# Reordering the front of a fused decoder kernel: state-space links, context normalization and head rows

## The diff under test

The list is rewritten, and some steps are split so that their parts can stand in different places: `cT` (transpose of the raw context) out of `context`, `taps` (the convolution on VectorE) out of `in`, `dt_log` (the softplus on ScalarE) out of `dt`, `shift` and `out_w` out of `ctx_rows`, `state` (the matmuls) out of `back`, `add` (the residual) out of `result`. In the front, the `dt` link stands between the taps, `cum` behind the two gate projections, context rows 0 and 1 behind `cum`, and context rows 2 and 3 behind `decay`; in the list, batch 1's `front` comes behind the query normalization and its `decay`, `state` and `back` in the loop. `in`, `out`, `gain` and `latent` of batch 1 move to later iterations. Context head rows of tiles 2 and 3 are copied from VectorE's banks rather than ScalarE's. Three waits are added where a buffer is shared (the context tile with `xdt`, the context rows with `yg`).

```diff
-        ORDER = [("turn0", b, 0) for b in range(B)] + [("ctx_var", b, 0) for b in range(B)] + [("in", 0, c) for c in (2, 3, 4, 5)] + [("dt", 0, 0)]
-        ORDER += [("ctx_rows", b, 0) for b in range(B)] + [("silu", 0, c) for c in (2, 3, 4, 5)] + [("in", 0, 0), ("in", 0, 1), ("exp_table", 0, 0), ("da", 0, 0)]
-        ORDER += [("context", 0, 0), ("cum", 0, 0), ("context", 1, 0), ("front", 0, 0), ("grow", 0, 0), ("context", 2, 0), ("context", 3, 0), ("decay", 0, 0)]
-        ORDER += [("in", 1, 2)] + each("head", 0, 0) + [("back", 0, 0), ("in", 1, 3)] + each("turn", 0, 0) + [("out", 0, 0), ("gain", 0, 0)] + each("sum", 0, 0)
-        ORDER += each("root", 0, 0) + [("value", 0, c) for c in range(4)] + [("rows2", 0, 0), ("latent", 0, 0)]
-        ORDER += each("head", 2, 0) + each("sum", 2, 0) + each("root", 2, 0) + each("head", 1, 0) + [("front", 1, 0), ("grow", 1, 0)] + each("norm", 2, 0)
-        ORDER += each("turn", 2, 0) + each("sum", 1, 0) + each("root", 1, 0) + each("turn", 1, 0) + [("decay", 1, 0), ("back", 1, 0)]
-
-        FIRST = {0: [("out", 1, 0), ("gain", 1, 0)], 2: [("latent", 1, 0)], 4: [("back", 2, 0)], 6: [("rows2", 2, 0)], 8: [("latent", 2, 0)],
-                 10: [("out", 3, 0), ("gain", 3, 0)], 16: [("latent", 3, 0)]}
-        LAST = {0: [("in", 1, 4)] + each("head", 0, 1), 1: [("in", 1, 5), ("rows2", 1, 0)] + each("value", 1, 0),
...
+        ORDER = [("turn0", b, 0) for b in range(B)] + [("out_w", 0, 0)] + [("ctx_var", b, 0) for b in range(3)]
+        ORDER += [("in", 0, 2), ("taps", 0, 2), ("in", 0, 3), ("taps", 0, 3), ("dt", 0, 0), ("in", 0, 4), ("taps", 0, 4), ("dt_log", 0, 0), ("da", 0, 0)]
+        ORDER += [("in", 0, 5), ("taps", 0, 5)] + [("silu", 0, c) for c in (2, 3, 4, 5)] + [("in", 0, 0), ("in", 0, 1), ("exp_table", 0, 0), ("cum", 0, 0)]
+        ORDER += [("cT", 0, 0), ("cT", 1, 0), ("ctx_rows", 0, 0), ("ctx_rows", 1, 0), ("front", 0, 0), ("grow", 0, 0), ("context", 0, 0), ("context", 1, 0)]
+        ORDER += [("cT", 2, 0), ("cT", 3, 0), ("ctx_var", 3, 0), ("head", 0, 0), ("decay", 0, 0), ("state", 0, 0), ("ctx_rows", 2, 0), ("ctx_rows", 3, 0)]
+        ORDER += [("context", 2, 0), ("context", 3, 0), ("in", 1, 2), ("back", 0, 0), ("taps", 1, 2), ("head", 0, 1), ("out", 0, 0)]
+        ORDER += each("turn", 0, 0) + [("gain", 0, 0)] + each("sum", 0, 0) + each("root", 0, 0)
+        ORDER += [("value", 0, 0), ("value", 0, 1), ("rows2", 0, 0), ("latent", 0, 0), ("shift", 0, 0)]
+        ORDER += each("head", 2, 0) + each("sum", 2, 0) + each("root", 2, 0) + each("head", 1, 0) + [("norm", 2, 0)] + each("sum", 1, 0) + [("norm", 2, 1)]
+        ORDER += each("root", 1, 0) + [("value", 0, c) for c in (2, 3, 4)] + [("front", 1, 0), ("value", 0, 5)] + each("turn", 2, 0) + each("turn", 1, 0)
+
+        FIRST = {0: each("head", 0, 1) + [("in", 1, 3), ("taps", 1, 3), ("grow", 1, 0), ("decay", 1, 0)], 2: [("state", 1, 0), ("back", 1, 0)],
+                 9: [("out", 2, 0), ("gain", 2, 0)], 10: [("latent", 2, 0)], 11: [("out", 3, 0), ("gain", 3, 0)], 12: each("norm", 2, 2), 16: [("latent", 3, 0)], 18: each("norm", 2, 3)}
+        LAST = {0: [("in", 1, 4), ("taps", 1, 4)], 1: each("value", 1, 0),
+                2: each("turn", 0, 1) + each("sum", 0, 1) + [("in", 1, 5), ("taps", 1, 5), ("out", 1, 0), ("gain", 1, 0)],
...
+        def by_vec(s, tile):
+
+            return s != 0 or tile in (2, 3)
...
@@ in the list walked by VectorE
+                    if b < 2:
+                        vec.wait_ge(act_full, for_act.number[("cT", 2 * b + 1)] + 1)
+                        vec.wait_ge(ln_rows, norm_count(1, 2 * b + 1))
                     vec.tensor_tensor(xdt[:, 2 * v:2 * v + 2, :].rearrange("p t (h n) -> p t h n", h=MH),
...
+                    if b == 0:
+                        vec.wait_ge(act_full, for_act.number[("uT", 1, B - 1)] + 1)
                     for c in range(2):
                         last = vec.scalar_tensor_tensor(out=yg[:, c, :], in0=xc[:, c, b * S:(b + 1) * S], scalar=M["skip"][:, c:c + 1],
```

More of the change, by code:

```diff
@@ new lines, in decoder @@
+        ORDER += each("root", 1, 0) + [("value", 0, c) for c in (2, 3, 4)] + [("front", 1, 0), ("value", 0, 5)] + each("turn", 2, 0) + each("turn", 1, 0)
[3 more added lines that the diff above has]
+                2: each("turn", 0, 1) + each("sum", 0, 1) + [("in", 1, 5), ("taps", 1, 5), ("out", 1, 0), ("gain", 1, 0)],
+                3: each("root", 0, 1) + [("rows2", 1, 0), ("value", 0, 6)],
+                4: [("in", 1, 0), ("in", 1, 1), ("latent", 1, 0), ("value", 0, 7)] + each("head", 2, 1) + [("silu", 1, c) for c in (2, 3, 4, 5)]
+                + [("exp_table", 1, 0)] + each("sum", 2, 1) + each("root", 2, 1),
+                5: each("head", 1, 1) + [("front", 2, 0), ("grow", 2, 0)],
+                6: each("norm", 2, 1) + each("sum", 1, 1) + each("root", 1, 1) + each("turn", 1, 1) + each("turn", 2, 1) + [("decay", 2, 0)],
+                7: [("state", 2, 0), ("back", 2, 0), ("front", 3, 0)] + each("value", 1, 1) + each("head", 0, 2),
+                8: [("grow", 3, 0)] + each("turn", 0, 2) + each("sum", 0, 2) + [("decay", 3, 0)], 9: [("rows2", 2, 0), ("state", 3, 0), ("back", 3, 0)],
+                10: each("head", 2, 2) + each("sum", 2, 2), 11: each("root", 2, 2) + each("head", 1, 2),
+                12: each("root", 0, 2), 13: each("turn", 2, 2) + each("turn", 1, 2) + each("sum", 1, 2) + [("halves", 0, 0)],
+                14: each("root", 1, 2) + [("rows2", 3, 0)] + each("value", 1, 2) + each("head", 0, 3), 15: each("turn", 0, 3) + each("sum", 0, 3),
+                16: each("head", 2, 3), 17: each("sum", 2, 3) + each("root", 2, 3), 18: each("head", 1, 3),
@@ L345, in decoder @@
             if b >= 1:
-                ORDER += {3: [("result", b - 1, 0)], 4: [("rows3", b - 1, 0)]}.get(h, [])
-                ORDER += {5: [("turn3", b - 1, 0)]}.get(h if b == B else h - 2, [])
+                ORDER += [("result", b - 1, 0)] if h == 3 else []
+                ORDER += {3: [("add", b - 1, 0)], 4: [("rows3", b - 1, 0)], 5: [("turn3", b - 1, 0)]}.get(h if b == B else (0, 0, 0, 0, 3, 4, 0, 5)[h], [])
             if 2 <= b < B and h < 2:
@@ L492, in head_rows @@
                     vec_has(("uT", 2, tile // 2))
-                t = vec_bank(("kr", u)) if s else act_bank(("kr", u))
+                t = vec_bank(("kr", u)) if by_vec(s, tile) else act_bank(("kr", u))
                 w = X0["wq"] if s == 2 else X0["wkv"][:, 0:512]
                 pe.matmul(t, (uT[0] if s else cnT)[:, tile // 2, tile % 2 * P:(tile % 2 + 1) * P], w, start=True, stop=True)\
-                  .then_inc(vec_full if s else act_full, 1)
+                  .then_inc(vec_full if by_vec(s, tile) else act_full, 1)
             def head_turn(s, tile):
@@ L502, in head_turn @@
                     pe.wait_ge(query_ready, tile + 1)
-                elif s == 1:
+                elif by_vec(s, tile):
                     vec_has(("kr", u))
@@ L576, in _ @@
                     pe.matmul(t[:, :, 1, :], K["ones"], da[:, 0::2, :], start=False, stop=True).then_inc(vec_full, 1)
-                elif kind == "context":
+                elif kind == "cT":
                     pe.wait_ge(c_in, 16)
@@ L582, in _ @@
                     last.then_inc(act_full, 1)
+                elif kind == "context":
                     rows_turn(1, b)
@@ L611, in _ @@
                               start=True, stop=True).then_inc(vec_full, 1)
-                elif kind == "back":
+                elif kind == "state":
                     pe.wait_ge(w_ready, b + 1)
@@ L983, in head_square @@
                 row, before = row_of(s, tile)
-                if s == 0:
+                if not by_vec(s, tile):
                     full(("kr", u))
@@ L991, in head_square @@
                     act.wait_ge(ssq_ready, u - 1)
-                act.activation(squares[u % 2], row if s else pbank(for_act, ("kr", u)), ACT.Square).then_inc(sq_ready, 1)
-                if s == 0:
+                act.activation(squares[u % 2], row if by_vec(s, tile) else pbank(for_act, ("kr", u)), ACT.Square).then_inc(sq_ready, 1)
+                if not by_vec(s, tile):
                     act.activation(row, pbank(for_act, ("kr", u)), ACT.Copy).then_inc(act_free, 1)
@@ L1036, in _ @@
                     copy_uT(0, b)
-                elif kind == "dt":
+                elif kind == "dt_log":
                     act.activation(ea, M["a_log"], ACT.Exp).then_inc(ea_ready, 1)
@@ L1058, in _ @@
                     act.activation(zs[:, c, of], pbank(for_act, ("in", b, c), size), ACT.Silu).then_inc(act_free, 1)
+                elif kind == "cT":
+                    copy_out(("cT", b), cT[:, b, :], pbank(for_act, ("cT", b), S))
                 elif kind == "context":
-                    copy_out(("cT", b), cT[:, b, :], pbank(for_act, ("cT", b), S))
                     act.wait_ge(xw_in, 16)
@@ L1298, in _ @@
                     rows(1, b, cx)
[L1299 to L1306, removed]
+                elif kind == "shift":
```

(18 more changed lines are left out.)

## The computation

```python
x = x + mamba(layernorm(x))                # in_proj to 772 columns; causal convolution of 4 taps over 512 of them, silu;
                                           # dt = softplus(..); decays exp(cumsum(-exp(A_log) * dt)); Y = (C B^T * decay) (x dt);
                                           # + D x; * silu(z); rms norm; out_proj
x = x + xattn(ctx_1024, layernorm(x))      # keys and values from layernorm(ctx) AND from the latents x (512 keys a batch),
                                           # queries from the latents; 8 heads of 64, l2-normalized q and k, softmax, Wo, layer norm
x = x + ffn(layernorm(x))                  # recurrence over the 4 batches
...
```

## The kernel as it stood

| What | Before |
|---|---|
| Median of three runs | 417.39 us |
| Profiled execution, its own time | 416.31 us |
| Its span in the trace | 414.5 us |
| TensorE (PE) matmul busy | 360.6 us (87%) |
| VectorE (DVE) busy | 252.3 us (61%) |
| ScalarE (ACT) busy | 223.6 us (54%) |
| GpSimd (POOL) busy | 85.6 us (21%) |
| PE busy in 20 to 25, 25 to 30, 45 to 50, 55 to 60 us | 0.44, 2.81, 2.18, 2.17 us of 5 each |
| Granted clock in 25 to 30, 30 to 35, 50 to 55 us | 0.50, 0.61, 0.66 (1.00 is 2.4 GHz) |
| PE busy in 180 to 190, 200 to 210 us | 10.00, 10.00 of 10 |

### Its profile

The page is one execution under the profiler, slowest core; times in us unless marked ns, Lnnn a source line. Parts: engine busy times, 40 slices in busy tenths (PEclk is TensorE's granted clock), DMA queues, the critical chain, the costliest instruction groups (busy, mean ns, idle before and its releaser), DMA issues.

```text
span 414.5 us, 8334 instructions
## 1 busy us (share of the span) xinstructions
PE 360.6 (87%) x3250; PEld 224.5 (54%) x3250; DVE 252.3 (61%) x659; ACT 223.6 (54%) x441; POOL 85.6 (21%) x127
## 2 busy tenths in 40 slices
PE   2849769879899999899989798899978888699997
PEld 1436346546567556656647644355545655347637
DVE  4958694876685634543534477656884555876361
ACT  2376446995748685676534634398765333422120
POOL 4300444024622623080102111110200020010000
PEclk9968988999999999999999998899999889988999
DMA  7400000000004000000004000000000000000000
GB/s 250 190 1 2 0 1 2 0 2 3 0 2 153 8 0 2 2 0 2 3 2 172 0 2 1 2 3 2 3 3 3 2 0 0 2 1 3 24 0 25
DMA packets 4949, 8.99 MB, mean 22 GB/s; under 512 B 432, under 2 KB 3632, under 8 KB 4656
## 3 DMA queue, kind: packets, MB, share of 16 engines
q1 hardware_dynamic: 4912, 8.48, 6.0%
HBM read 7.95 MB, written 0.52 MB: 20 GB/s over the span
## 4 chain that ended last, share of the span: by engine, by line
PE 63%; DVE 17%; ACT 13%; issue 3%; DMA 2%; SPq 0%; POOL 0%; DVEq 0%; ACTq 0%
PE ps L520 6%; PE ps L650 5%; PE ps L937 4%; PE ps L917 4%; PE ps L662 4%; PE ps L495 4%; PE ps L919 4%; PE ps L730 2%; DMA cx<-in_ctx 2%; PE ps L673 2%; PE ps L834 2%; DVE regA L1325 2%; ACT regB L1095 2%; PE ps L510 2%; PE ps L483 2%
## 5 line engine op out<-in xcount | busy, mean ns | idle before, releaser
L1095 ACT ACTIVATE regA<-ps,shift,rnk 128x256 f32<-128x256 f32 x80 | 38.2, 574 | 8.8 <-PE ps L650 8.8
L1665 POOL TENSOR_TENSOR rnk<-ssq,half 128x8 f32<-128x8 f32 x24 | 40.4, 1685 | 2.0
L1525 DVE TENSOR_REDUCE regA<-ps 128x6 f32<-128x768 f32 (+1 forms) x36 | 30.6, 865 | 13.5 <-PE ps L806 13.5
L1149 ACT ACTIVATE regA<-ps 128x384 f32<-128x384 f32 x64 | 27.4, 494 | 15.2 <-PE ps L810 15.2
L1650 POOL TENSOR_SCALAR rtmp<-mv 128x2 f32<-128x2 f32 x24 | 6.2, 258 | 121.6 <-DVE mv L1225 121.3
L1193 ACT ACTIVATE regA<-ps 128x512 f32<-128x512 f32 x18 | 10.8, 597 | 37.3 <-PE ps L917 37.2
L968 ACT ACTIVATE regA<-ps 128x256 f32<-128x256 f32 (+2 forms) x44 | 20.8, 507 | 12.5 <-PE ps L835 9.4
L1095 ACT ACTIVATE regB<-ps,shift,rnk 128x256 f32<-128x256 f32 x48 | 23.3, 577 | 2.9 <-PE ps L650 2.8
L1625 DVE TENSOR_TENSOR regA<-regA,ps 128x512 f32<-128x512 f32 x18 | 12.4, 686 | 17.0 <-PE ps L919 17.0
L473 PE MATMUL ps<-w_k,urow 128*128 128x128 f32 x40 | 8.9, 327 | 14.0 <-DMA w_k<-in_k 7.4
L917 PE MATMUL ps<-uT,regB 128*128 128x512 f32 x36 | 20.4, 650 | 0.0
(11 more groups left out here) (292 smaller groups left out, 889.2 us busy)
## 6 DMA issues: line engine op xcount, KB each, us to landing
regB<-in_e SPq DMA_DIRECT2D x1, 1736.0 KB, 6.7
w_x<-in_xw SPq DMA_DIRECT2D x1, 1219.0 KB, 10.5
w_l<-in_l SPq DMA_DIRECT2D x1, 773.0 KB, 10.9
regA<-in_h SPq DMA_DIRECT2D x1, 544.0 KB, 5.0
w_m<-in_m SPq DMA_DIRECT2D x1, 530.0 KB, 6.5
w_f<-in_f SPq DMA_DIRECT2D x1, 514.5 KB, 9.8
x<-in_x SPq DMA_DIRECT2D x2, 256.0 KB, 3.1
cx<-in_ctx SPq DMA_DIRECT2D x1, 512.0 KB, 8.0
```

Source lines behind the costliest of these rows:

```text
L1095: last = act.activation(pT[n % XH][:, 2 * v + kt, :], scores[:, kt, :], ACT.Exp, bias=shift[:, 1:2], scale=rnk[:, v, 2 * b + kt, n % XH:n ...
L1149: act.activation(pT1[:, (b - LAG) % 3, key[2], :], pbank(for_act, ("col", *key), 3 * P), ACT.Exp, scale=1.0 / 11.3125)\
L1525: last = vec.tensor_reduce(mx[:, b % 2, i, heads, :], scores[:, :, 0:3 * P].rearrange("p g (m k) -> p g m k", m=3), AX.X, ALU.max)
L1665: pool.tensor_tensor(rnk[:, s, tile, :], ssq[:, s, tile, :], half[:, 0:XH], ALU.pow).then_inc(rnk_ready, 1)
```

## Forecast, written ahead of the run

Bound: a VectorE, ScalarE and GpSimd chain before the loop, TensorE from the first sim. First stretch 7 us plus second 2 put the first sim 9 earlier; less what the loop takes back, net 7: 410 us, range 404 to 415.5.

## Measured

Run time went down by 2.5%.

The changed kernel took 406.01 us, the median of four executions (403.89 to 407.99), beside 417.55 us (415.69 to 417.79) for the kernel before. The medians differ by 11.5 us. The ratio of the two is put at 0.9749, with a 95% interval of 0.9705 to 0.9793; of 417.55 us that is 10.5 us (8.6 to 12.3). So the kernel is faster, and the last microsecond isn't certain.

What follows compares the result with a forecast made beforehand.

Steps and rivals of the forecast that it cites:

- The bound: Ahead of the loop one chain through VectorE, ScalarE and GpSimd; from the first sim at 65.67 us TensorE, over 90% busy.
- First stretch: Up to batch 0's gain: dt between the taps and one convolution chunk fewer move gain from 45.57 to about 38.5: 7 us.
- Second stretch: From gain to first sim: batch 1's front no longer delays the query norm, its decay and state leave the path: 2 us.
- 0.27 us of wait: Ahead of the first sim: part of the saving from batch 1's decay and state leaving the path, 0.27 us.
- about 2 of TensorE's 3.14 us wait for the query norm: Ahead of the first sim: batch 1's front stops delaying the query norm, saving about 2 of 3.14 us.
- 1.8 us lost to the shift constants and two more value products: Ahead of the first sim: 0.8 us lost to the shift constants and 1 to two more value products.
- a risk for the new kernel: The clock fell to half after TensorE's idle stretch and may do so again; no size given.
- Given back in the loop: State product (1.9 us) and a projection enter the loop, plus a stall or two; 9 us earlier becomes net 7.
- a stall or two of 1 us: In the loop: batch 1's links stand closer to sim of batch 1, opening a stall or two of 1 us.
- The feared 4 to 5 us of waiting ahead of batches 1 and 2: Later chains hold TensorE before sim at iterations 8 and 16, 4 to 5 us each, giving about 418 us.

## Afterwards

### Why the prediction was right, and where its sizes were off

The main cause of the measured outcome is the new order of the stretch that ends with batch 0's gain: there TensorE waits for a chain of small steps over VectorE, ScalarE and GpSimd, and the chain's end, the gain, comes 8.6 us sooner. With that stretch alone put back in the old order, but for a few small steps, and all else as changed, the kernel took 417.41 us, a ratio of 1.0019 [0.9977, 1.0062] to the kernel before, where the whole change has 0.9749 [0.9705, 0.9793]. Nothing of the gain that the times can tell is left without it.

**The bound.** The prediction said that one chain over VectorE, ScalarE and GpSimd sets the first sim and that from there on the work of TensorE sets the end. It held. The first sim went from 65.67 to 53.94 us and the last output projection from 216.92 to 206.41. With only the dt link put back behind the taps, the two points moved by 3.98 and 3.92 us: the loop passes a later start on whole.

**First stretch, forecast at 7 us, measured at 8.6.** The gain went from 45.57 to 36.98 us. The parts, each put back in the changed kernel: dt behind all taps costs 3.98 us at the first sim, since TensorE then waits 5.40 us for da, the product that the cumulative sum takes in, while the softplus ahead of it runs on ScalarE; the context rows ahead of da cost 0.90 more; a second convolution chunk ahead of the gain costs 2.82. The sum is 7.7 us if they add. What makes up the rest wasn't tried alone: it may be the order of the context transposes and copies, or that of the head rows, or the parts may not simply add. The term was too small because the prediction put decay at 29 us and the gain at 38.5, where decay came at 28.10 and the gain 8.9 us behind it: the single chunk of taps (33.78 to 36.0 us) followed the gate at once, with no wait for ScalarE's share as in the kernel before (1.36 us, from 41.0 to 42.37 us). The clock is not what this stretch gained by, though it was 0.50 from 24 to 32 us before and 1.00 after: an execution with the same list up to the gain, but a clock of 0.66 and then 0.50 from 20 to 28 us, had the gain only 0.23 us later.

**Second stretch, forecast at 2 us, measured at 3.1.** From gain to first sim the kernel before took 20.10 us, the changed one 16.96. With batch 1's front put back ahead of the query norm, and its decay, state product and back ahead of the first sim, it took 20.43 us. The prediction's sum was 0.27 us of wait and 1.9 us of state product gone, about 2 of TensorE's 3.14 us wait for the query norm gone, and 1.8 us lost to the shift constants and two more value products. The state product held: 1.90 us. The wait gained nothing: the turns start 14.74 us behind the gain before and 14.78 after, since the query norm is ready hardly sooner. VectorE now waits for GpSimd's root in the midst of it and ends it at 51.17 us, 14.2 behind the gain:

```profile
50.48 0.69 DVE L1293 TENSOR_TENSOR regB<-regB,rnk 128x512 f32<-128x512 f32 x1 [0.37 <-POOL rnk L1681]
```

The 3.14 us of TensorE's wait are filled by 3.45 us of value products. The 0.27 us gave way to a wait of 0.28 us for ScalarE's copies of the turned rows.

The term that the prediction put at nothing is the turns themselves. They took 3.18 us before (60.31 to 63.49) and 1.91 after (51.76 to 53.67), 1.3 us less, which with the state product makes the 3.1. After the 3.14 us wait the granted clock fell from 1.00 to 0.50, the lower level of 1.2 GHz, while the turns ran, 0.64 in their mean; in the changed kernel, with no such wait, they ran at 1.00, the full 2.4 GHz. The Trainium skill ("TensorE: Matmul & The Clock Gate", section "What's actually happening") has a hardware monitor that sets the array's clock by how busy the array has lately been; these two stretches agree with it. The prediction named the clock only as a risk for the new kernel.

A faster clock alone would not have brought this, though. In the kernel before, batch 1's decay ended on VectorE at 63.71 us, behind work of its own, and held the state product until then whatever the turns did; at the full clock only the state product itself would have been shorter, by 0.4 us (1.90 against 1.50 us at 1.00). With decay and state product put back and the turns at 1.00, TensorE waited 0.57 us for decay, and the stretch was no shorter than before. The faster turns count only because decay left the path.

Nor do the two stretches simply add. Beside the old first stretch the changed second one took 18.51 us from gain to first sim, 1.6 less than before and not 3.1: the head rows of the latents ran at a mean clock of 0.57 there, 6.38 us instead of 5.29.

**Given back in the loop, forecast at 2 us, measured at 1.2.** The loop went from 151.25 to 152.47 us. Here the prediction's figure is not the sum of its own terms: the state product (1.9 us), a projection (two matmuls, 1.02 us in the changed kernel) and a stall or two of 1 us come to 4 or 5, which would have made the forecast 412 to 413 us. That it took off only 2 is luck. What it left out is that the two value products which it charged ahead of the first sim leave the loop: four matmuls, 1.88 us. TensorE is busy 1.48 us more in the loop, and idle 0.26 us less. A stall of the kind that it expected did come, behind the first sims:

```profile
63.79 1.14 PE L660 MATMUL ps<-regA 64*128 64x256 f32 x8 [1.32 <-ACT regA L987]
```

But it is the longest of the changed kernel's loop, and the old loop had waits of 1.94, 1.38 and 1.32 us. The feared 4 to 5 us of waiting ahead of batches 1 and 2 didn't come.

**The total.** Forecast 410 us, 7 less than before; measured 406.01, 11.5 less by the medians and 10.5 by the ratio. At the end of the loop the account closes at 10.5 us: 8.6 + 3.1 - 1.2. The forecast came to 7 at the same point. What follows the loop has the same matmuls in both and varies with the clock, so that the microsecond between 10.5 and 11.5 can't be assigned.

### What to carry to other kernels

When one chain of small steps over several engines stands ahead of a dense stretch, list for each link what else its engine does ahead of it, and let the short link that feeds another engine (here 0.2 us of VectorE ahead of a softplus on ScalarE) go first, so that its latency hides behind work that is needed anyway. Work for later batches belongs behind the start of the dense stretch if the engine that is dense takes over only its matmuls (here 1.5 us more in the loop for 3.1 us less ahead of it). Before a slow clock is given a price, look whether the next step waits for another engine anyway. To judge such a change, compare the starts of matching instructions in the two traces, at the end of the changed stretch and at the end of the next; the whole execution's time carries noise of stretches that weren't touched.

### What the runs showed of the hardware

- The stretch behind the loop has the same 1702 matmuls in all eight traces, and took 195.38 us at a mean granted clock of 0.97, 197.58 at 0.95 and 201.51 at 0.93. Between the first and the last, both with the changed kernel's order there, that is 6 us, over half of the whole change, in work that their edits didn't touch.
- One order, up to the gain, was granted 1.00 in one execution and 0.66, then 0.50, from 20 to 28 us in another. The fall cost the front's transposes 0.9 us and the chain at most 0.23 us, since VectorE and ScalarE were busy there nearly all the while (3.80 to 4.00 of each 4 us).
- The same 16 matmuls of batch 1's state product, which stand alone on the chain ahead of the first sim, took 1.50 us at a clock of 1.00, 1.90 at 0.78 and 2.57 at 0.56.
- Repeated transposes in two idle gaps (22 more matmul instructions) held the clock only for a time: it was 1.00 from 20 to 24 us, 0.80 from 24 to 28 (0.50 without them) and 0.50 from 28 to 32.
